# Graph attention in pairs of chunks: one PSUM bank and one add per pair, 880 chunks in place of 832

**Profile.** How to read it: one execution, slowest core, us unless ns; L and a number is a source line. 1 busy time by engine, 2 the same in 40 slices (tenths; PEclk the granted TensorE clock), 3 DMA queues, 4 the chain that set the end, 5 groups by cost and what they waited for, 6 DMA issues and landing times. The chain is left out here.

```text
span 2932.6 us, 42047 instructions
## 1 busy us (share of the span) xinstructions
PE 2249.9 (77%) x11082; PEld 1391.0 (47%) x11166; DVE 2210.3 (75%) x6165; ACT 896.2 (31%) x2255; POOL 1773.1 (60%) x1969
## 2 busy tenths in 40 slices
PE   2777776588898788888776769877887878788736
PEld 1544444355555455555444545444554545545424
DVE  7688998899999999999977744655575655666568
ACT  6521010022233222232115533333333333333313
POOL 0565666566666566666542166777777777777720
PEclk9988996589999889999887769988998989999868
DMA  5433333233433333444350013222232222222258
GB/s 152 130 103 98 107 107 95 75 104 100 109 103 104 102 100 104 102 109 108 95 171 3 4 40 80 64 60 75 62 71 67 73 60 57 66 60 67 60 169 295
DMA packets 168327, 272.03 MB, mean 93 GB/s; under 512 B 45430, under 2 KB 87988, under 8 KB 168084
## 3 DMA queue, kind: packets, MB, share of 16 engines
q0 software_dynamic: 67008, 127.12, 19.3%
q1 hardware_dynamic: 101076, 142.09, 14.8%
HBM read 228.24 MB, written 40.84 MB: 92 GB/s over the span
## 5 line engine op out<-in xcount | busy, mean ns | idle before, releaser
L724 POOL DMA_INDIRECT Gb<-table,idx x560 | 584.4, 1044 | 361.0 <-PE pb L1261 199.2
L1167 PE MATMUL pb<-big,early 128*128 128x512 f32 (+1 forms) x832 | 452.6, 651 | 47.2 <-ACT Gb L807 36.6
L1181 PE MATMUL pb<-early,Gb 128*128 128x256 f32 x1568 | 435.4, 425 | 46.0 <-ACT Gb L807 44.1
L1261 PE MATMUL pb<-Gb,Sall 128*128 128x264 f32 x1120 | 413.7, 468 | 55.8 <-DVE big L1494 55.7
L1494 DVE TENSOR_TENSOR big<-big,pb 128x264 f32 x832 | 350.1, 421 | 106.1 <-PE pb L1261 77.3
L2139 DVE TENSOR_SCALAR x_sb<-iota,x_sb 128x576 bf16<-128x576 f16 x1024 | 392.8, 425 | 0.0
L724 POOL DMA_INDIRECT early<-table,idx x272 | 285.1, 1048 | 169.1 <-PE pb L1261 100.2
L1181 PEld LDWEIGHTS pb<-early,Gb 128*128 128x128 f32 x1568 | 315.1, 212 | 125.5 <-ACT Gb L807 47.8
L658 POOL DMA_INDIRECT dl<-table,idx x288 | 282.6, 981 | 106.8 <-issue 94.3
L1152 PE MATMUL pb<-x_sb 128*128 128x512 bf16 x940 | 342.8, 410 | 1.1 <-DVE x_sb L2139 0.8
L658 POOL DMA_INDIRECT tab<-table,idx x272 | 267.2, 982 | 82.9 <-issue 82.3
(11 more groups left out here) (418 smaller groups left out, 3684.5 us busy)
## 6 DMA issues: line engine op xcount, KB each, us to landing
Sall<-dlT SPq DMA_DIRECT2D x208, 256.0 KB, 3.5
Y<-idx SPq DMA_DIRECT2D x96, 256.0 KB
big<-Y SPq DMA_DIRECT2D x16, 1024.0 KB, 10.9
x_sb<-in_x_dram SPq DMA_DIRECT2D x8, 1536.0 KB, 13.9
Gb<-table,idx POOLq DMA_INDIRECT x560
early<-table,idx POOLq DMA_INDIRECT x544
out_dram<-x_sb SPq DMA_DIRECT2D x24, 256.0 KB
dl<-table,idx POOLq DMA_INDIRECT x288
```

The source lines that it names most:

```text
L724: g.indirect_dma_start(out=G1[i % 3][:, k, :], out_offset=None, in_=g1.table, in_offset=bass.IndirectOffsetOnAxis(ap=g1.idx[:, c:c + 1], a ...
L1167: t = pe.matmul(pbank[b][:, 0:nt * 128], W1s[:, w, k, f * 128:f * 128 + 128], xT[:, t0:t0 + nt, k * 128:k * 128 + 128], start=k == 0, stop ...
L1181: t = pe.matmul(pbank[b][:, 0:D], hh[:, bi % 2, f, j * 128:j * 128 + 128], W2s[:, w, f, :], start=f == 0, stop=f == 3)
L1261: pe.matmul(sbank[c % 3][:, 0:g1.R], S1[:, i % 2, k, :], G1[(i - 2) % 3][:, k, :], start=True, stop=True).then_inc(p_sum, 1)
```

**Starting point.**

| | us |
|---|---|
| median of 3 runs | 2928.47 |
| lowest and highest | 2926.91 and 2930.85 |
| the profiled execution, its own time | 2934.38 |
| its span in the trace | 2932.6 |
| VectorE (DVE) busy | 2210.3 |
| TensorE (PE) busy | 2249.9 |
| GpSimd (POOL) busy | 1773.1 |
| first and last start of the add L1494 | 170.0 and 1533.1 |

**Reference program.**

```python
h = (x @ W).reshape(N, 8, 32)                       # N = 6250
alpha = leaky_relu(a_src[src] + a_dst[dst], 0.2)
ex = exp(alpha - amax[dst])
denom = segment_sum(ex, dst, N)
attn = ex / (denom[dst] + 1e-16)
out = segment_sum(h[src] * attn[:, :, None], dst, N).reshape(N, 256) + bias
out = elu(out + x)
out = layernorm(out) * ln_scale + ln_bias           # then the residual, and the second layer norm
```

**Modification.** Each tile's edges now take an even number of chunks, so that two neighbours always belong to one tile: 880 chunks, 110 groups. TensorE sums the two in one bank (start on the first, stop on the second), and VectorE adds the bank once. Both engines load four registers a group where they loaded eight. In the middle stage the division by the sum of weights moves from VectorE to GpSimd, which does it ten tiles ahead; TensorE's order there puts the `B` multiplications ahead of the transposes, and what waits for GpSimd's statistics is placed one round later for tiles below 45.

```diff
-            q.NCH = -(-(-(-q.E // BLK) + T * q.n - (q.n - 1)) // q.W) * q.W
+            q.NCH = -(-(2 * (-(-q.E // (2 * BLK)) + T - 1) if q.n == 1 else -(-q.E // BLK) + T * q.n - 1) // q.W) * q.W
...
             for kind, n in mid_g:
+                if kind == "n":
+                    uh = acc1[:, n, 0:256].rearrange("p (h c) -> p h c", c=32)
+                    g.tensor_tensor(uh, uh, rec1[:, n, :].unsqueeze(2).broadcast_to([128, 8, 32]), ALU.mult).then_inc(g_mid, 1)
+                    continue
...
+                for i in range(0 if k == 0 else k + 9, min(k + 10, T)):
+                    go.append(("n", i))
                 if k < T:
-                    row[0] = [("n", k), ("u", k)]
+                    row[0] = [("u", k)]
...
-                po += [("tr", i) for i in ft] + [("ft", i) for i in xt] + [("B", i) for i in bt]
+                po += [("B", i) for i in bt] + [("tr", i) for i in ft] + [("ft", i) for i in xt]
...
-                    late2.append((k + 2, group_of(k - 2)))
+                    late2.append((k + (3 if k - 2 < 45 else 2), group_of(k - 2)))
...
-                        late3.append((k + 2, group_of(i)))
+                        late3.append((k + (3 if i < 45 else 2), group_of(i)))
...
-                        if c >= 3:
-                            pe.wait_ge(v_add, c - 2)
-                        pe.matmul(sbank[c % 3][:, 0:g1.R], S1[:, i % 2, k, :], G1[(i - 2) % 3][:, k, :],
-                                  start=True, stop=True).then_inc(p_sum, 1)
+                        m = c // 2
+                        if k % 2 == 0 and m >= 3:
+                            pe.wait_ge(v_add, m - 2)
+                        t = pe.matmul(sbank[m % 3][:, 0:g1.R], S1[:, i % 2, k, :], G1[(i - 2) % 3][:, k, :],
+                                      start=k % 2 == 0, stop=k % 2 == 1)
+                        if k % 2 == 1:
+                            t.then_inc(p_sum, 1)
...
-                        pe.load(regs, g1.tm[0:1, K1 * 128 + i * CG:K1 * 128 + i * CG + CG])
+                        pe.load(regs, g1.tm[0:1, K1 * 128 + i * CG:K1 * 128 + i * CG + CG:2])
...
-                    if (i - 2) * CG + k >= LAG:
-                        add((i - 2) * CG + k - LAG)
+                    if k % 2 == 1 and (i - 2) * CG + k >= 3:
+                        add((i - 2) * PG + k // 2 - 1)
```

More of the change, by code:

```diff
@@ L168, in build @@
         zc = sb("zc", [128, NSL, CH, 8])[:, :, :, :]
+        rec1 = Sall[:, 0:392].rearrange("p (t h) -> p t h", h=8)
         me, mr, mx = (early[:, 768 * n:768 * n + 768].rearrange("p (s d) -> p s d", s=3) for n in range(3))
@@ L495, in sp_unsorted @@
                 sp.dma_start(slots1.rearrange("(p c) w -> p (c w)", p=128),
-                             fillu[:, 0:832, :].rearrange("p n w -> p (n w)")).then_inc(l_fu, 16)
+                             fillu[:, 0:NC1, :].rearrange("p n w -> p (n w)")).then_inc(l_fu, 16)
                 sp_tile_map(sp, g1, s_tu, 1, l_tmu, l_tmlu)
@@ L722, in pool_program @@
                     if i >= 3 and k % 4 == 0:
-                        g.wait_ge(p_sum, (i - 3) * CG + k + 4)
+                        g.wait_ge(p_sum, ((i - 3) * CG + k + 4) // 2)
                     g.indirect_dma_start(out=G1[i % 3][:, k, :], out_offset=None, in_=g1.table,
@@ L727, in pool_program @@
             gc = Tick(s_g)
+            g.wait_ge(s_xz, 2)
             for kind, n in mid_g:
+                if kind == "n":
+                    uh = acc1[:, n, 0:256].rearrange("p (h c) -> p h c", c=32)
+                    g.tensor_tensor(uh, uh, rec1[:, n, :].unsqueeze(2).broadcast_to([128, 8, 32]), ALU.mult).then_inc(g_mid, 1)
+                    continue
                 mv, rs, last = (mv2, rs2, "ag") if kind == "p2" else (mv3, rs3, "g3")
@@ L872, in scalar_program @@
                     if e >= 2:
-                        a.wait_ge(p_sum, CG * (e - 1))
+                        a.wait_ge(p_sum, CG // 2 * (e - 1))
                     a.copy(S1[:, e % 2, :, :].rearrange("p c n -> p (c n)"), pbank[0][:, :].bitcast(b16)).then_inc(a_w32, 1)
@@ L992, in mid_order @@
                 third = [("l0", i) for i in lt], [("l1", i) for i in lt], [("t3", i) for i in tt], [("g3", i) for i in tt]
-                vo += row[0][0:1] + row[1][0:1] + third[0] + row[0][1:2] + row[1][1:2] + third[1] + third[2] + row[1][2:3] + third[3]
+                vo += row[1][0:1] + third[0] + row[0] + row[1][1:2] + third[1] + third[2] + row[1][2:3] + third[3]
                 for _, i in third[1]:
@@ L1242, in tensor_program @@
             tab31s = tab31f.rearrange("p (t w) -> p t w", w=3)
-            regs = [pe.alloc_register(f"per_{k}") for k in range(CG)]
+            regs = [pe.alloc_register(f"per_{k}") for k in range(CG // 2)]
             for i in range(NG1 + 2):
@@ L1272, in tensor_program @@
                             t = pe.matmul(pbank[1][:, n * 48:n * 48 + 48], ST1[:, i % 2, n, :],
-                                          tab31s[:, bass.ds(pe.snap(regs[n], min_val=0, max_val=T * 16), 16), :], start=True, stop=True)
+                                          tab31s[:, bass.ds(pe.snap(regs[n // 2], min_val=0, max_val=T * 16), 16), :], start=True, stop=True)
                         t.then_inc(p_ad, 1)
@@ L1354, in vector_program, with pair_block @@
             c = Tick(s_v)
-            def shift7(out, in_, add):
+            def pair_block(out, in_, add):
                 v.tensor_scalar(nchi[:, :], in_, float(add), None, ALU.add).then_inc(*c.one())
                 v.wait_ge(*c.now())
-                v.tensor_scalar(nchi[:, :], nchi[:, :], 7, None, ALU.arith_shift_right).then_inc(*c.one())
+                v.tensor_scalar(nchi[:, :], nchi[:, :], 7, 2046, ALU.logical_shift_right, ALU.bitwise_and).then_inc(*c.one())
                 v.wait_ge(*c.now())
@@ L1368, in padded_chunks @@
             def padded_chunks(cum):
-                shift7(nch[:, :], tot[:, :], 127)
+                pair_block(nch[:, :], tot[:, :], 255)
                 prefix(cum, nch[:, :])
@@ L1461, in vector_program @@
                     v.tensor_copy(g1.tab[:, 16 * m2:16 * m2 + 8], pbank[2 + m2 % 2][:, 264:272]).then_inc(v_tw, 1)
-                v_chunks1(v, c, i, shift7, prefix)
+                v_chunks1(v, c, i, pair_block, prefix)
                 if i == UNS:
-                    v_unsorted(v, c, shift7, prefix, padded_chunks, offsets, tile_counts)
+                    v_unsorted(v, c, pair_block, prefix, padded_chunks, offsets, tile_counts)
                 if i >= UNS:
@@ L1477, in vector_program @@
             finish_shift(v, c, g1)
-            LAG = 2
-            regs = [v.alloc_register(f"dvr_{k}") for k in range(2 * CG)]
+            NP1, PG = NC1 // 2, CG // 2
+            regs = [v.alloc_register(f"dvr_{k}") for k in range(2 * PG)]
             def add(n):
-                i, k = divmod(n, CG)
-                rg = CG * (i % 2)
+                i, k = divmod(n, PG)
+                rg = PG * (i % 2)
                 if k == 0:
-                    v.load(regs[rg:rg + CG], g1.tm[0:1, n:n + CG])
+                    v.load(regs[rg:rg + PG], g1.tm[0:1, 2 * n:2 * n + CG:2])
                 if n == 0:
@@ L1549, in vector_program @@
                         v_sort(v, c, op, tile_counts)
-            for n in range(NC1 - LAG, NC1):
-                add(n)
+            add(NP1 - 1)
             for r in regs:
                 v.free_register(r)
-            rec = Sall[:, 0:392].rearrange("p (t h) -> p t h", h=8)
+            rec = rec1
             v.memset(x_sb[:, T - 1, :], 0.0).then_inc(s_xz, 1)
-            v.wait_ge(v_add, NC1)
+            v.wait_ge(v_add, NP1)
             v.tensor_scalar(rec[:, :, :], acc1[:, 0:T, 256:264], 1e-16, None, ALU.add).then_inc(*c.one())
             v.wait_ge(*c.now())
-            v.reciprocal(rec[:, :, :], rec[:, :, :]).then_inc(*c.one())
-            v.wait_ge(*c.now())
+            v.reciprocal(rec[:, :, :], rec[:, :, :]).then_inc(s_xz, 1)
             for kind, i in mid_v:
                 u, g = acc1[:, i, 0:256], i
-                if kind == "n":
-                    uh = u.rearrange("p (h c) -> p h c", c=32)
-                    v.tensor_tensor(uh, uh, rec[:, i, :].unsqueeze(2).broadcast_to([128, 8, 32]), ALU.mult).then_inc(v_mid, 1)
                 if kind == "u":
-                    v.wait_ge(v_mid, v_at[("n", i)])
+                    v.wait_ge(g_mid, g_at[("n", i)])
                     v.wait_ge(p_mid, p_at[("A", i)])
@@ L1738, in v_map_row, with v_chunks1 @@
                                 ALU.mult).then_inc(made, 1)
-        def v_chunks1(v, c, step, shift7, prefix):
+        def v_chunks1(v, c, step, pair_block, prefix):
             if step == 1:
@@ L1753, in v_chunks1 @@
             if step == 3:
-                shift7(dd[:, :], dd[:, :], 0)
+                pair_block(dd[:, :], dd[:, :], 0)
             if step == 4:
-                shift7(nch[:, :], off[:, :], -1)
+                pair_block(nch[:, :], off[:, :], -1)
             if step == 5:
```

(4 more changed lines are left out.)

**Effect.**

| | before | after |
|---|---|---|
| median, us | 2927.69 | 2756.38 |
| lowest and highest, us | 2922.84 and 2930.85 | 2753.12 and 2760.11 |
| span in the trace, us | 2932.6 | 2755.5 |
| loop of graph 1, first to last start of an add, us | 1363.1 | 1223.4 |
| middle stage, from there to the last copy into the second graph's table, us | 196.7 | 161.5 |

What follows compares the result with a forecast made beforehand. The prediction took VectorE and TensorE as both nearly full in graph 1's loop, with TensorE binding after the change. 2928 less 45 us (loop) and 20 us (middle stage) gave 2863 us, range 2812 to 2912.

Steps and rivals of the forecast that it cites:

- The step that failed: Graph 1's loop: the binding engine changes from VectorE to TensorE, so of VectorE's 138 us only about 45 reach the end.
- The terms that were mis-sized: TensorE in graph 1's loop: 48 more chunks cost 43 us, six more register stalls 8 us; four-register loads give back 30.
- The stall at the register load: TensorE in graph 1's loop, 131.5 us before: loading four registers in place of eight gives back 30 us.
- The waits for the add: TensorE in graph 1's loop: most of 89 us goes, since a bank comes free three pairs back, not three chunks.
- The 15 us of waits for the sort's masks: TensorE in graph 1's loop: some 15 us of these waits counted against the 51 us of added TensorE time.
- The price of more chunks: Graph 1's loop: 48 more chunks and six register stalls cost TensorE 51 us; six more groups cost VectorE some 27.
- The middle stage: After graph 1's loop: 19.5 us of division leave VectorE, some of its 20 us statistics wait is covered; counted 20 us.
- GpSimd's division: Middle stage: GpSimd, otherwise idle there, takes the 19.5 us of division from VectorE.
- The way to a slower time: TensorE already sets graph 1's loop, stall not halved, GpSimd's divisions delay statistics; 51 us stay, about 2970 us; slower 0.10.

**Why the predicted gain was too small.**

The kernel ended at 2756 us; forecast were 2863, with a range down to 2812. The direction was right and the size was not: 65 us were to go, and 173 went.

**The main cause.** VectorE, more than TensorE, set the pace of graph 1's loop, and the change takes nearly half of its adds away. With 880 chunks but an add for each the kernel took 1.0123 of the time before; summing pairs in one bank, with TensorE still loading eight registers, brought it to 0.9518, which is 177 us. Doing each of the 440 adds of the changed kernel twice brought 136 of them back. With two banks in place of three, so that TensorE waits for the adds in the old order, the time was the same (0.9416 against 0.9409). So some 136 of the 177 us are shown to be VectorE's work, and the order of the waits is not the cause. The other 41 came back only where each chunk had a bank and a register of its own again; TensorE's register stall is 53 us longer there (134.7 against 81.7), but they were not divided further.

VectorE did not hold the loop alone. In the kernel before, splitting TensorE's load of eight registers in two, with VectorE's work unchanged, took 46 us.

**How the sum closes.** In the order in which the runs take it apart: 48 more chunks +72 us, the pairs -177, four registers on TensorE in place of eight -32, the middle stage -36; together -173, by ratios to the kernel before (1 - 0.9409 is 173 us).

**The step that failed** is that the binding engine would change from VectorE to TensorE, so that of 138 us that leave VectorE only about 45 reach the end. What left VectorE in the loop was 107 us of busy time (1245.9 to 1138.5; the forecast counted an add at the 421 ns of its record, but 440 more of them cost 322 ns of busy time each where every add was done twice, and 345 where each chunk had its own), and the loop became 139.7 us shorter: as much as left arrived, and 32 us of VectorE's idle time went as well. That VectorE still sets the pace after the change is shown by the doubled adds: 142 us more of its busy time made the loop 138 us longer.

The terms that were mis-sized are TensorE's. The forecast put its work at 43 us more and its register stall at 22 us less (8 more for six groups, 30 less for four registers), as if its busy time, 526 of 600 us, were fixed work. In the loop its busy time fell by 53 us (1110 to 1057) with 48 more chunks, at a clock of 0.86 before and 0.93 after, and the stall by 101 (129.9 to 29.0). Much of this came from relieving VectorE: at 880 chunks, with eight registers on TensorE, pairs took TensorE's busy time from 1180 to 1076 us with the same matmuls, and the stall from 134.7 to 81.7. And with the clock of the changed kernel, but each add done twice, TensorE was busy 1109 us again. The clock explains part of it; the likely reason for the rest is that records of matmuls that follow closely overlap (one of 512 columns is 0.38 us long, and the next starts 0.22 us after it), and less so where VectorE sets the pace. No run isolates this.

**The stall at the register load** was forecast to give back 30 us when four registers are loaded in place of eight. With eight loaded again in the changed kernel the time was 0.9518 of that before, where it is 0.9409 with four: 32 us, as forecast. In the trace the stall lost 53 us by it (81.7 to 29.0), and 48 more were gone already with eight registers (129.9 to 81.7), which the forecast did not expect.

**The waits for the add**, 89 us, were to go for the most part; the forecast's 45 us come out only if some 51 of them go. They stayed: 78.9 us after. With two banks in place of three they were 92.7 us, and the kernel was no slower. They were no reserve to be counted. The 15 us of waits for the sort's masks did not go either: in front of the sort's prefix sums, where nearly all of them lay, they rose from 15.3 to 33.1 us. The waits in the loop, before and after:

```profile
PE pb L1261 <- DVE big L1494: 89.0, 61, 6.0
PE pb L1123 <- DVE x_sb L1980: 15.3, 21, 1.6
```

```profile
PE pb L1272 <- DVE big L1509: 78.9, 35, 8.8
PE pb L1132 <- DVE x_sb L1990: 33.1, 33, 3.6
PE pb L1285 <- issue: 29.0, 73, 0.6
```

**The price of more chunks** was put at 51 us of TensorE's time and 27 of VectorE's. With 880 chunks, an add for each and the new middle stage it is 72 us for six groups, if the stage is worth there what it is worth in the changed kernel. The loop was 68.8 us longer; TensorE was busy 70 us more in it and VectorE 49, so this run does not say which of the two set the price.

**The middle stage** was sized at 20 us and gave 36, measured by putting the old stage back into the changed kernel. The 19.5 us of division left VectorE, but its busy time in the stage fell by 12 us only (140.0 to 127.9). Its waits gave more: the earlier place of `B` in TensorE's order, which the forecast did not count, goes with 15.0 us less waiting (20.3 to 5.3), and the waits for GpSimd's statistics fell by 11.5 (20.0 to 8.5). GpSimd's division was harmless, as forecast: 615 ns each, and 0.9 us of waiting for them.

**The way to a slower time**, TensorE setting the loop, the stall not halved and the 51 us staying, did not occur: the stall fell to less than a quarter. In the run with an add for each of the 880 chunks the time did rise, to 1.0123, but there the work of both engines had grown.

**What to carry to other kernels.**

Where two engines both look nearly full, neither busy share says which one binds: TensorE's busy time holds its stretches at the lower clock, and here it shrank with the same matmuls once VectorE had fewer adds. Look at the clock first, and put work back on one engine alone. Here 142 us of VectorE's busy time made the loop 138 us longer, nearly one for one; 53 us of stall put back on TensorE cost 32 us. So VectorE was the tighter bound, and TensorE's stalls still had a price. Waits between the two engines are not savings to be added up; halving the work of the one that binds paid here, even at the price of 6% more chunks.

**What the runs showed of the hardware.**

TensorE stood for 1.5 us at a load of eight registers, did eight short matmuls, and then the clock was granted at 0.52 from 712.8 to 716.2 us; where it stood for 0.65 us, the 512 columns behind it still took 0.38 us. Splitting one load of eight into two of four lifted the clock from 0.91 to 0.98 between 600 and 1400 us. The Trainium skill, "TensorE: Matmul & The Clock Gate", section "A second HAM failure mode: psum-queue depth-cycling", tells of a kernel in which frequent short idle times between groups of matmuls make the clock swing between its two levels, which costs throughput while the median matmul is as long as at the upper level. The trace agrees: the median matmul of 512 columns took 379 ns in the kernel before as in the changed one, and the mean 410 and 380. What makes the idle time is a register load here, and the cycling through PSUM banks there.

The register load's stall depends on more than the count of registers. At eight registers it was 129.9 us in 102 stalls (1.27 us) before, and 81.7 in 90 (0.91 us) once VectorE had fewer adds; at four it was 29.0 in 73 (0.40 us). The Trainium skill, "Runtime: NRT & Kernel Launch", section "Instruction fetch mechanics", puts a register load at about 200 ns a register, where it speaks of the loads at a launch; that makes an estimate of 1.6 us for eight and 0.8 us for four. The stalls are 0.3 to 0.7 us shorter than that; that the rest is hidden behind matmuls already issued is an inference, which no run here tests.

An add of 128 x 264 elements has a record of 420 ns on VectorE, but 440 more of them, each right ahead of another add, cost 322 ns of busy time each.
